# Cross-attention and MoE on eight cores: when the sixth and seventh units of MoE weights are sent for

### Which function is being tuned?

```python
# attention: x (8, 100, 512), context (8, 361, 512), 32 heads of 16
q = x @ Wq.T
k_raw = context @ Wk.T
v_raw = context @ Wv.T
q = _rmsnorm(q)
k = _rmsnorm(k)
attn = jax.nn.softmax(jnp.einsum('bhnd,bhmd->bhnm', q, k) * scale, axis=-1)
out = jnp.einsum('bhnm,bhmd->bhnd', attn, v)
# MoE: E = 16, MOE_D = 352, K = 6
scores = jax.nn.softmax(h @ gate_w.T, axis=-1)
topk_w, topk_idx = jax.lax.top_k(scores, K)
cw = cw.at[jnp.arange(T)[:, None], topk_idx].add(topk_w)
for e in range(E):
    g = h @ w_gate[e].T
    u = h @ w_up[e].T
    out = jax.nn.silu(g) * u @ w_down[e].T
    y = y + cw[:, e:e + 1] * out
# whole
x = x + attention(layernorm(x), context)
x = x + moe(layernorm(x))
```

### What was edited?

The queue's wait for the last scores stands ahead of unit 5 instead of unit 7 (`RAW` is 7).

```diff
             for u, (j, which) in enumerate(order):
                 i, before = raw_index(u), raw_before(u)
-                if u == RAW:
+                if u == RAW - 2:

                     sp.wait_ge(scores_done, STEPS)
```

### What did one profiled run look like?

One profiled execution on the slowest core, in us unless ns is written; L12 is line 12 of the kernel. 1 busy time (PEld: TensorE's weight loads), 2 busy tenths in 40 slices (PEclk: granted clock), 3 DMA queues, 4 the chain that ended last, 5 costly groups with the idle time before them and its releaser, 6 DMA issues.

```text
span 152.0 us, 2357 instructions; the slowest of 8 cores (150.1 to 152.0 us)
## 1 busy us (share of the span) xinstructions
PE 139.4 (92%) x917; PEld 96.6 (64%) x917; DVE 123.2 (81%) x160; ACT 99.0 (65%) x101; POOL 1.5 (1%) x16
## 2 busy tenths in 40 slices
PE   0989979977899799999999999999999999999992
PEld 0426367646567377777777777777777777777781
DVE  0454967897998889999999989898998989898341
ACT  3045068477999589994949679494959769480210
POOL 2000000000000100000000000000000000000000
PEclk9999999999999999999999999999999999999999
DMA  5999999999300999999999999999999999100001
GB/s 131 211 298 257 348 393 323 306 336 328 140 4 13 334 297 302 306 325 351 321 358 351 338 356 336 330 369 332 347 343 354 341 326 392 71 0 0 0 0 54
DMA packets 6277, 39.23 MB, mean 258 GB/s; under 512 B 692, under 2 KB 892, under 8 KB 2044
## 3 DMA queue, kind: packets, MB, share of 16 engines
q1 hardware_dynamic: 6268, 39.10, 77.0%
HBM read 38.90 MB, written 0.20 MB: 257 GB/s over the span
## 4 chain that ended last, share of the span: by engine, by line
PE 68%; DMA 10%; DVE 8%; ACT 5%; issue 4%; SPq 2%; ACTq 0%
PE g_bank L951 20%; PE u_bank L951 20%; PE y_bank L972 18%; DMA w_v<-in_w_qv 10%; PE at_bank L962 2%; PE acc_bank L860 2%; PE s_bank L841 1%; ACT probs L424 1%; ACT w_hi L382 1%; SPq L311 1%; PE lg_bank L1001 1%; DVE ms L550 1%; PE g_bank L1001 1%; DVE kn L575 1%; DVE wv_lo L636 1%
## 5 line engine op out<-in xcount | busy, mean ns | idle before, releaser
L540 DVE TENSOR_TENSOR w_lo<-raw,w_hi 128x2048 fp32r<-128x2048 f32 x33 | 74.5, 2283 | 0.1
L382 ACT ACTIVATE w_hi<-raw 128x2048 fp32r<-128x2048 f32 x31 | 57.3, 1913 | 0.0
L510 ACT ACTIVATE a_hi<-at_bank 128x400 fp32r<-128x400 f32 x11 | 5.6, 505 | 25.1 <-PE at_bank L962 25.1
L972 PE MATMUL y_bank<-w_hi,a_hi 128*100 128x512 f32 x40 | 15.8, 395 | 0.0
L972 PE MATMUL y_bank<-w_hi,a_lo 128*100 128x512 f32 x40 | 15.7, 393 | 0.0
L972 PE MATMUL y_bank<-w_lo,a_hi 128*100 128x512 f32 x40 | 15.7, 392 | 0.0
L951 PE MATMUL u_bank<-w_hi,h_hi 128*100 128x512 f32 x44 | 14.4, 408 | 0.0
L951 PE MATMUL g_bank<-w_hi,h_hi 128*100 128x512 f32 x44 | 13.9, 396 | 0.3 <-ACT h_hi L493 0.3
L951 PE MATMUL g_bank<-w_lo,h_hi 128*100 128x512 f32 x44 | 13.8, 394 | 0.0
L951 PE MATMUL g_bank<-w_hi,h_lo 128*100 128x512 f32 x44 | 13.7, 393 | 0.0
L951 PE MATMUL u_bank<-w_lo,h_hi 128*100 128x512 f32 x44 | 13.7, 392 | 0.0
(11 more groups left out here) (143 smaller groups left out, 188.3 us busy)
## 6 DMA issues: line engine op xcount, KB each, us to landing
raw<-in_w_moe SPq DMA_DIRECT2D x33, 1024.0 KB, 15.3
ck<-in_ck SPq DMA_DIRECT2D x4, 448.0 KB, 7.7
w_q<-in_w_qv SPq DMA_DIRECT2D x2, 512.0 KB, 11.8
w_v<-in_w_qv SPq DMA_DIRECT2D x2, 512.0 KB, 16.0
head_sb<-in_head SPq DMA_DIRECT2D x1, 352.0 KB, 3.3
out<-x SPq DMA_DIRECT2D x2, 100.0 KB
```

The lines of the kernel that those rows point to most:

```text
L382: nc.scalar.activation(part(u, 0)[:, :, :], raw[raw_index(u)][:, :, :], ACT.Copy).then_inc(hi_made, 1)
L510: nc.scalar.activation(a_parts[j % 2][0][:, :, :].rearrange("p k t -> p (k t)"), at_bank[:, j % 2, 0:FT * N], ACT.Copy).then_inc(a_hi_made, 1)
L540: nc.vector.tensor_tensor(part(u, 1)[:, :, :], raw[raw_index(u)][:, :, :], part(u, 0)[:, :, :].bitcast(F32), ALU.subtract).then_inc(lo_mad ...
L972: last = nc.tensor.matmul(y_bank[0:N, :], a_parts[j % 2][a][:, f, :], part(u, b)[:, f, :], start=(j == 0 and f == 0 and n == 0), stop=(j = ...
```

### What were the times without the change?

| | before |
|---|---|
| time, median of 3 (lowest, highest) | 164.01 us (153.55, 168.66) |
| the profiled execution: span of its slowest core, core 3 | 152.0 us |
| spans of the 8 cores in it | 150.1 to 152.0 us |
| mean granted TensorE clock, core 3 | 1.000 |
| busy share: TensorE, VectorE, ScalarE | 92%, 81%, 65% |
| MoE loads and the other loads, queue q1: share of 16 engines' span | 77.0% |
| chain that ended last: TensorE, DMA, VectorE, ScalarE | 68%, 10%, 8%, 5% |
| load of a MoE unit, median from issue to landing | 15.3 us |

### Faster or slower?

New time over old: 1.0056, so slower.

| | before | after |
|---|---|---|
| time, median of 4 (lowest, highest) | 158.78 us (153.32, 168.66) | 159.56 us (154.05, 168.32) |
| ratio after / before | | 1.0056, 95% interval 1.0034 to 1.0077 |
| ratio when timed again (12 and 18 runs) | | 1.0072, 95% interval 1.0040 to 1.0103 |
| the profiled execution: span of its slowest core | 152.0 us (core 3) | 152.3 us (core 2) |

The medians also hold executions in which the cores of one die ran at a lower granted clock; the ratios leave those out. By the ratios the kernel is slower by 0.6 to 0.7%, about 1 us. That is clear of the noise and within 2%.

The account below looks back on a forecast made before the run. TensorE, gapless from about 53 us, bounds the kernel; the last load lands 6.4 us later but its split ends 5.6 us before use, adding 0 us: 164.0 us against a median of 164.01 us, range 153.5 to 167.5 us.

Parts of the forecast that it names:

- The length of the splits: In the MoE stage, splitting the last unit was to take 1.9 us on ScalarE and 2.3 us on VectorE.
- the absence of any gain: For the whole kernel: nothing is removed, 0 to half a microsecond added; faster by over 2% had chance 0.04.
- the last landing: On the DMA queue: 28 units from 46.7 us need 89.7 us, so the last lands at about 136.4 us, 6.4 us later.
- the last split: On VectorE, end of the MoE stage: ends at 140.6 us, 5.6 us before TensorE wants the unit at 146.2 us.
- high parts of late units: On ScalarE, from the twentieth unit on: eat idle time, about 2.2 us in each 8.7 us, and delay nothing of TensorE's.
- the use of the same unit: On TensorE: it wants the last unit at 146.2 us, split by 140.6 us, so 5.6 us are left.
- one core's mean rate: On the DMA queue from 46.7 us: before, 26 units landed in 83.3 us, 3.2 us each.
- The slower way that the prediction named: DMA never above 296 GB/s, 3.54 us per unit: last lands about 147.3 us, median 169.3 us; slower by over 2%: 0.16.

### Why was the prediction wrong?

The prediction said: no change, 0 to at most half a microsecond at the end. Measured were 0.6% and, timed again, 0.7% more, about 1 us.

**The main cause.** Two 1 MB units of weights moved from time in which the DMA engines were idle into the MoE stage, in which they are full. At the 345 GB/s of that stage a unit takes 3.0 us to load and TensorE uses one in 2.9 us, so the lead is never won back. The loads came late for the first step of each unit's work, the split that ScalarE makes of the loaded weights (up to 18.4 us of waiting on one core, none before); the splits held up the high and low parts of the activations behind them, and TensorE waited for those at the down products: the MoE stage, from its first matmul to the start of the last down product, grew from 93.4 us to as much as 94.6 us on one core and 95.1 us in another execution. With 2 MB of the later loads left out evenly, and the wait still where the change put it, the kernel took 0.9984 (0.9966 to 1.0002) of the time before, and the stage 93.4 us on every core.

**What held.** The length of the splits and the absence of any gain. It forecast the last landing at about 136.4 us; the transfers ended between 132.5 and 135.6 us. It had the last split well ahead of its use, and it was: VectorE ended it at 141.9 us on the slowest core, and the last down product began at 146.5 us. No wait of TensorE for weights is recorded in the profile of the changed kernel; it waited for the activations.

**The step that failed.** The prediction said that the high parts of late units, which ScalarE makes, "from the twentieth unit on eat idle time of ScalarE (about 2.2 us in each 8.7 us) and delay nothing of TensorE's". On the slowest core they were late from the tenth unit on, at 67.6 us, and each of the three splits of a chunk can wait: 17 waits, 18.4 us, against 25.1 us of spare time in all. In single chunks the late splits used up the 2.2 us and also the 1.5 us by which the activations' low part used to be ready ahead of the down product. The prediction compared the load with the use of the same unit, where 5.6 us were left, and not with the work that stands behind the load in an engine's order, where only these two, 3.7 us together, were left.

**Why from the tenth unit.** The prediction took one core's mean rate. The two cores of a pair (0 and 1, 2 and 3, and so on) do not get the same bandwidth at the start of the stage. In every pair the core that began it 0.1 to 1.2 us later, each counted from its own first instruction, waited longer: 14.4, 18.4, 16.1 and 15.5 us against 11.1, 6.7, 3.9 and 5.3 us; when the kernel was profiled again it was so in all four pairs too (in two of the variants, pairs less than 0.2 us apart did not follow it). The neighbour of the slowest core was first late at the 22nd unit, at 100.5 us, near what the prediction said. That the head start of one core takes the bandwidth from the other is read from their rates (238 against 287 GB/s from 50 to 54 us); it was not changed by itself. The metric is the slowest core.

**What the order does.** Putting the high part of the activations ahead of the last of a chunk's three splits did not help: with late loads the kernel took 1.0180 of the time before, largely because the low part then stood behind a late split on VectorE, while the same order with early loads took 1.0005. So the loss is not this one place in ScalarE's line; it is late data ahead of work on two engines. An order with no split ahead of the activations was not tried.

**The slower way that the prediction named**, a rate that never passes 296 GB/s, did not come: 54 to 60 us had 320 GB/s on the slowest core, and 100 to 120 us had 345 GB/s. Its working was also off: 28 units of 3.54 us from 46.7 us on end at 145.8 us, not 147.3 us, so that way would have cost 3.8 us and not 5.3 us. The measured median of 159.56 us lies in the stated range, 153.5 to 167.5 us, by the width of that range alone: it was as wide as the spread of three timings, and the forecast of 164.0 us was their median. Neither says anything of an effect of 1 us.

**How near the edge it was.** With the wait for the last scores one unit earlier still, at the fifth, the kernel took 1.0352 of the time before: about 0, 1 and 5.4 us for none, two and three units moved. The loss is not in proportion to the delay. The chain of waits shows a closed loop of buffers (load, split, release, load) of 28.7 to 29.8 us a turn, where TensorE needs 26.0 us for the nine units of a turn; that this loop makes the excess is argued from the chain.

What stays open: when the 2 MB were left out of the eighth to tenth units instead of evenly, the kernel took 1.0081 of the time before, and the one execution that was profiled, the fastest of them, shows no wait of TensorE, so where that time went is not known; and the cost of moving one unit alone, which was not tried.

### What carries over to other kernels?

When a load moves out of idle DMA time into a stage in which loads are slower than use, compare its new landing not with the use of that data but with the next thing in line behind the instruction that waits for it, on every engine it passes, and on the core that gets the least bandwidth. Slack that nearly covers two delayed units may not cover a third: here two cost 1 us together, and the third about 4.4 us more, where its load takes 3.0 us. And an order of work that is free with early data can be dear with late data, so price it in the state in which it will run.

### What did the runs show of the hardware?

The two cores of a pair had uneven rates at the start of the stage and even ones later. Stretches of cores 2 and 3 of after (the last column is GB/s), first core 2:

```profile
46.00:48.00 2.00, 1.97 (x54) 1.36 (x52) 1.43 (x4) 1.64 (x5) 0.00 (x0) 1.00 0.05 8
48.00:50.00 2.00, 1.93 (x10) 0.94 (x10) 1.80 (x9) 1.82 (x2) 0.00 (x0) 1.00 0.90 324
50.00:54.00 4.00, 2.96 (x21) 2.12 (x19) 3.39 (x9) 2.40 (x5) 0.56 (x1) 1.00 1.05 238
```

then core 3:

```profile
46.00:48.00 2.00, 1.90 (x50) 1.32 (x43) 1.83 (x7) 1.64 (x4) 0.00 (x0) 1.00 0.86 238
48.00:50.00 2.00, 1.55 (x8) 0.49 (x5) 1.78 (x9) 1.15 (x1) 0.00 (x0) 1.00 1.00 418
50.00:54.00 4.00, 3.41 (x21) 2.66 (x22) 3.47 (x7) 3.02 (x5) 0.56 (x1) 1.00 0.99 287
```

Each core's times count from its own first instruction, and how far the two begin apart is not in the traces; by these times core 3 sent its loads 0.7 us ahead of core 2 (45.23 and 45.90 us). It had 418 GB/s from 48 to 50 us; then core 2 had 238 and core 3 287 GB/s, and from 100 to 120 us they had 345 and 348 GB/s. By 54 us core 3 had moved about 2.5 MB and core 2 about 1.6 MB; the difference of 0.85 MB, some 2.5 us at 345 GB/s, was not made up, and the transfers ended at 132.6 and 135.3 us. The Trainium skill's page HBM Reference, section Specifications (TRN2), says that the two cores of a memory domain share its bandwidth, about 358 GB/s each when both stream and well above that for one alone. The trace agrees with the share, at 345 to 348 GB/s; the 418 GB/s of core 3 fit a neighbour that had hardly begun, which the traces cannot place in time. A DMA share of 1.0 in the windows does not tell them apart: it stood at 0.99 to 1.05 at 238, 287 and 418 GB/s alike.
